# LN1's statistics a pass ahead, two experts' weight splits moved, and two record buffers in a one-core decoder layer

## The chip, the core and the metric

The kernel runs on one core of a Trainium2 chip. The metric is the device time of one execution in microseconds (us); lower is better. The engines named below are TensorE (PE), VectorE (DVE), ScalarE (ACT), GpSimd (POOL) and SyncE (SP). They run their own instruction streams and meet only at semaphores. SP, ACT and POOL issue DMAs.

## What is computed

A decoder layer on 8 batches of 256 rows of 256 numbers, in float32, with layer norms without weights:

```python
x = x + retention(layernorm(x), W_Q, W_K, W_V)        # causal, decay 0.99, one head, no softmax
x = x + cross_attention(layernorm(x), ctx, wq, wk, wv, wo_w, wo_b)
                                                      # 16 heads of 16, rotary positions, causal softmax
x = x + experts(layernorm(x), gate_w, w1, w3, w2)
# experts: top 2 of 8 by the gate's logits, weights renormalised over the two,
# each silu(x @ w1[e]) * (x @ w3[e]) @ w2[e], with 1024 hidden columns
```

## The kernel before, in words

The program has two halves. The first is a software pipeline over batches, in which each engine calls its own `body(s1, s2, s3)`. Batch s1 is in stage 1: LN1, the retention, LN2, and the projections k, v and q of the cross attention with their rotation and their split into two float16 parts. Batch s2, the one before, is in stage 2: scores, maxima, exps, weighted values. Batch s3, two before, is in stage 3: output projection, x2, LN3, the router, and its rows' records, which GpSimd scatters to the buffer `xs` in HBM, ordered by expert. `stages` (L243) writes the order out by hand, the same for every engine: two straight bodies fill the pipeline, a loop of three turns with two bodies each runs six more, and two bodies drain it.

The order inside a body is the order of each engine's queue:

- VectorE (L1222): LN1's statistics (bn_stats, bn_aggr; L1232), maximum 0, normalise to `xn`, rotate k, maxima 1 and 2, the remainder of k, maximum 3, x2 and LN3's statistics of s3, maxima 4 and 5, the decay product `a`, `x2n` of s3, x1 and LN2, the router's ranking of s3, rotate q, the remainder of q, attention (division by the sum) for head group 0, the records of s3, attention for group 1.
- GpSimd (L383): LN1's deviation (variance plus epsilon, to the power -0.5; L368 and L370), LN3's deviation and two copies of `x2n` into the records `rec`, LN2's deviation, six masks, the addition of the bias to x1, then four indirect DMAs that scatter `rec` (L414).
- TensorE (L861): ctx transposes, k, the values, xn transposes, qT, output projection, v, retention scores, the transposed maxima `mT`, K transposes (L751), retention, shifted scores e0 to e5 with the exps between them, the q projection, weighted values 0, q transposes (L751), weighted values 1; scores s0 to s5 stand between the first of these.
- ScalarE (L522): copies out of PSUM, the exps, and the rounding of k and q to float16.

There is one `rec` for each of the two choices, so `x2n` of a batch waits on VectorE until the scatters of all batches before it have landed (L1262).

The second half runs the experts over 39 slots of up to 128 rows. Every expert's float32 weights are loaded by SP into one buffer `raw_w` (`load_expert`, L285), rounded by ScalarE to a float16 part (`round_weights`, L516), and VectorE takes the remainder as a second float16 part (`rest_of_weights`, L1216). There are three parts, w1, w3 and w2, and two buffers in `wsplit`, of which the second is also the space of the exps. An expert's load waits until the part before it in `raw_w` has been split. In the kernel before, expert 0 is loaded at the start; ScalarE rounds it in the first drain body and VectorE takes its remainders at the start of the last; then SP loads expert 1, whose w1 and w3 are split after the first slot's hidden products have begun. At the end of the first half SP and ScalarE write padding records behind every expert's rows (`padding`, L257), and GpSimd waits for the scatters and this padding before it loads the first slot's rows (L425).

Of the kernel before, what the change touches and what calls it, by code (L numbers as in the profile page):

```python
# [17 lines left out]
P = 128  # L18
# [78 lines left out]
def build(nc, x, ctx, pos, w_q, w_k, w_v, wq, wk, wv, wo, wo_b, gate_w, w1, w3, w2, out):  # L97
# [3 lines left out]
    with ExitStack() as stack:  # L101
# [69 lines left out]
        rec = [sb(f"rec{c}_", [P, TB, REC]) for c in range(TOPK)]  # L171
# [5 lines left out]
        dest, dest_i = sb("dest", [P, TOPK * TB]), sb("dest_i", [P, TOPK * TB], U32)  # L177
# [56 lines left out]
        for n in ("stored", "scattered"):  # L234
            sem(n)
# [7 lines left out]
        def stages(engine, body):  # L243

            def batch(b):
                return Batch(b % 2, b, b + 1)

            body(batch(0), None, None)
            body(batch(1), batch(0), None)
            with engine.Fori(0, (B - 2) // 2) as i:  # L250
                at = [Batch(k % 2, 2 * i + k, engine.snap(engine.to_reg(2 * i + (k + 1)))) for k in range(4)]
                body(at[2], at[1], at[0])
                body(at[3], at[2], at[1])
            body(None, batch(B - 1), batch(B - 2))
            body(None, None, batch(B - 1))
# [63 lines left out]
        def _(pool):  # L319
# [30 lines left out]
            for c in range(TOPK):  # L350
                link(nc.gpsimd.memset(rec[c][:, :, D + 2:REC], 0.0))
# [9 lines left out]
            pool.dma_start(xs[PADROW:PADROW + P, :], padrec[:]).then_inc(S["scattered"], 16)  # L361
# [21 lines left out]
            def body(s1, s2, s3):  # L383
                if s1:
                    deviation("ln1", s1, ag[s1.par], ve[s1.par], rs[s1.par])
                if s3:
# [4 lines left out]
                    for c in range(TOPK):  # L391
                        last = nc.gpsimd.tensor_copy(rec[c][:, :, 0:D], x2n[:])
# [12 lines left out]
                if s3:  # L405
# [5 lines left out]
                    for c in range(TOPK):  # L411
                        for j in range(TB):
                            col = c * TB + j
                            pool.indirect_dma_start(  # L414
                                out=xs, out_offset=bass.IndirectOffsetOnAxis(ap=dest_i[:, col:col + 1], axis=0),
                                in_=rec[c][:, j, :], in_offset=None).then_inc(S["scattered"], 16)
# [4 lines left out]
            pool.wait_ge(S["scattered"], 16 + 16 * TOPK * TB * B)  # L421
# [46 lines left out]
        def _(act):  # L468
# [53 lines left out]
            def body(s1, s2, s3):  # L522
# [115 lines left out]

            act.wait_ge(S["pv1_ps"], B)
            for part, ready in enumerate(("w1_ready", "w3_ready")):  # L640
                act.wait_ge(S[ready], 2 * 16)
                round_weights(wsplit[:, 2 * WSIZE + part * KB * F:2 * WSIZE + (part + 1) * KB * F], part)
# [18 lines left out]
        def _(pe):  # L661
# [199 lines left out]
            def body(s1, s2, s3):  # L861
# [188 lines left out]
        def _(dve):  # L1050
# [143 lines left out]
            def records(bt):  # L1194
# [4 lines left out]
                V.tensor_copy(rec[0][:, :, D + 1], w_first[:])  # L1199
                V.tensor_tensor(rec[1][:, :, D + 1], w_first[:], ex[:], ALU.mult)  # L1200
                for ch in range(TOPK):
                    numbers = tok[:, TB * bt.b:TB * (bt.b + 1)] if isinstance(bt.b, int) else tok[:, bass.ds(TB * bt.b, TB)]
                    last = V.tensor_copy(rec[ch][:, :, D].bitcast(I32), numbers)
# [8 lines left out]
                V.tensor_copy(dest_i[:], dest[:]).then_inc(S["dest_i"], 1)  # L1212
# [9 lines left out]
            def body(s1, s2, s3):  # L1222
                if not s1 and not s2:

                    for part in range(WPARTS):
# [200 lines left out]
```

## Time and profile before

| | |
|---|---|
| runs of the kernel | 748.36, 737.81, 741.01 us; median 741.01 |
| profiled execution | 737.28 us |
| its span, first to last instruction | 735.7 us |
| mean granted TensorE clock | 0.944 of full speed |

A granted clock of 1.00 is 2.4 GHz, one of 0.50 is 1.2 GHz. In the timelines a row is a run of equal instructions: start in us, time in us, engine, line and operation, what it writes and reads, how often, and in brackets the idle time of the engine before it and what released it. "Ends" are start plus time. The pipeline takes the span up to about 342 us, the drain's last part goes to about 374 us, and the expert slots fill the rest.

### The profile page before, as it was taken

The page shows a single profiled execution, that of the slowest core. Times are in us where ns is not written, and L with a number is a line of the kernel's source. Part 1 is how long each engine was busy: PE and PEld are TensorE (multiplying, and loading weights), DVE is VectorE, ACT ScalarE, POOL GpSimd, SP SyncE. Part 2 cuts the span into 40 slices and gives each one's busy share as a digit, 9 for nine tenths or more (in the row PEclk, how much of TensorE's full clock was granted, in tenths as well). Part 3 has the DMA queues.
Part 4 walks back from the last instruction along what each step waited for, and adds up shares of the span by engine and source line. Part 5 has one row for each costly group of instructions (what it writes and reads, how often), then busy time and mean ns, then how long its engine had stood idle before and what let it go on. Part 6 is the DMA issues. An engine that isn't in the chain of part 4 may idle for free.

```text
span 735.7 us, 20210 instructions
## 1 busy us (share of the span) xinstructions
PE 633.8 (86%) x7760; PEld 518.1 (70%) x7761; DVE 433.7 (59%) x817; ACT 276.7 (38%) x322; POOL 213.5 (29%) x267
## 2 busy tenths in 40 slices
PE   4779998989898989884178999999999999999993
PEld 3556766666666666542167888898888889889892
DVE  7255878678786878847535553735447354643331
ACT  2325453435344444630043433425343252522220
POOL 5102234343424252434211132222222223222222
PEclk9979999999999999966579999999999999999999
DMA  8300010101010000004414251434315243112110
GB/s 268 105 0 31 1 45 30 44 31 43 29 43 29 14 29 14 29 16 140 158 46 178 61 174 33 138 86 127 98 34 175 49 136 90 28 27 33 29 27 9
DMA packets 32197, 49.18 MB, mean 67 GB/s; under 512 B 4289, under 2 KB 25665, under 8 KB 32161
## 3 DMA queue, kind: packets, MB, share of 16 engines
q1 hardware_dynamic: 20192, 31.87, 12.5%
q0 software_dynamic: 9216, 14.19, 9.4%
q10 hardware_dynamic: 2752, 2.63, 1.0%
q8 instruction: 23, 0.38, 0.2%
q14 instruction: 14, 0.11, 0.0%
HBM read 36.93 MB, written 12.67 MB: 67 GB/s over the span
## 4 chain that ended last, share of the span: by engine, by line
PE 64%; DVE 15%; issue 7%; ACT 4%; POOL 4%; DMA 3%; SPq 1%; DVEq 1%; ACTq 0%; POOLq 0%
PE psum L976 25%; PE psum L987 14%; PE psum L714 5%; PE psum L804 5%; DVE m L1163 3%; POOL xs L414 3%; DVE wsplit L1219 2%; DVE rden L1170 2%; PE psum L782 2%; PE psum L787 2%; PE psum L700 2%; PE psum L751 1%; PE psum L705 1%; PE psum L845 1%; ACT wsplit L519 1%
## 5 line engine op out<-in xcount | busy, mean ns | idle before, releaser
L976 PE MATMUL psum<-v,wsplit 128*128 128x128 f16 x2496 | 145.5, 220 | 0.3 <-issue 0.3
L976 PEld LDWEIGHTS psum<-v,wsplit 128*128 128x128 f16 x2496 | 142.9, 99 | 1.8 <-issue 0.8
L1339 DVE TENSOR_TENSOR est<-psum,est 128x1024 f32<-128x1024 f32 x39 | 47.7, 1223 | 115.1 <-PE psum L976 114.9
L439 POOL DMA_INDIRECT out_dram<-x,meta x39 | 62.0, 1590 | 130.6 <-DVE x L1380 122.7
L987 PE MATMUL psum<-wsplit,KS 128*128 128x256 f16 x624 | 72.5, 273 | 11.3 <-issue 7.6
L593 ACT ACTIVATE est<-psum 128x1024 f32<-128x1024 f32 x39 | 39.9, 1024 | 105.2 <-PE psum L976 105.2
L976 PE MATMUL psum<-xn,wsplit 128*128 128x128 f16 x1248 | 73.7, 221 | 2.7 <-issue 1.6
L987 PEld LDWEIGHTS psum<-wsplit,KS 128*128 128x128 f16 x624 | 58.9, 98 | 23.8 <-issue 17.3
L976 PEld LDWEIGHTS psum<-xn,wsplit 128*128 128x128 f16 x1248 | 71.5, 99 | 5.5 <-issue 5.2
L1219 DVE SCALAR_TENSOR_TENSOR wsplit<-raw_w,wsplit 128x2048 f32 (+1 forms) x24 | 54.2, 2289 | 21.8 <-ACT wsplit L519 14.9
L433 POOL DMA_DIRECT2D xrec<-xs x41 | 23.7, 578 | 144.3 <-issue 137.4
L1163 DVE TENSOR_REDUCE m<-psum 128x4 bf16<-128x1024 f32 (+1 forms) x48 | 57.1, 1215 | 5.8 <-PE psum L770 5.7
L329 POOL TENSOR_SCALAR_AFFINE_SELECT wsplit<-wsplit 128x512 f32<-128x512 f32 (+1 forms) x48 | 40.6, 852 | 45.0 <-ACT wsplit L495 45.0
L495 ACT ACTIVATE wsplit<-psum 128x1024 f32<-128x1024 f32 x48 | 48.1, 1020 | 11.3 <-PE psum L787 10.1
L600 ACT ACTIVATE KS<-est 128x1024 f16<-128x1024 f32 x26 | 27.4, 1053 | 59.8 <-DVE est L1339 59.8
L519 ACT ACTIVATE wsplit<-raw_w 128x2048 f32 (+1 forms) x24 | 44.9, 1905 | 11.9 <-PE psum L987 9.1
L414 POOL DMA_INDIRECT xs<-rec_,dest_i x32 | 35.9, 1122 | 38.0 <-DVE dest_i L1212 30.7
L1343 DVE TENSOR_TENSOR KS<-est,KS 128x1024 f16<-128x1024 f32 x26 | 31.8, 1223 | 22.5 <-ACT KS L600 22.5
L368 POOL TENSOR_SCALAR ve<-ag 128x2 f32<-128x2 f32 x24 | 5.4, 224 | 128.0 <-DVE ag L1122 127.8
L987 PE MATMUL psum<-wsplit,QS 128*128 128x256 f16 x312 | 36.2, 273 | 5.5 <-issue 3.7
L804 PE MATMUL psum<-wsplit,vpad 128*32 128x128 f32 (+1 forms) x512 | 35.4, 340 | 4.3 <-ACT wsplit L495 4.1
L987 PEld LDWEIGHTS psum<-wsplit,QS 128*128 128x128 f16 x312 | 29.5, 98 | 11.8 <-issue 8.5
(213 smaller groups left out, 1003.9 us busy)
## 6 DMA issues: line engine op xcount, KB each, us to landing
raw_w<-in_L_ffn_w_dram SPq DMA_DIRECT2D x24, 1024.0 KB, 5.3
xrec<-xs POOLq DMA_DIRECT2D x42, 130.0 KB, 2.4
cin<-in_ctx_dram SPq DMA_DIRECT2D x8, 256.0 KB, 2.7
xin<-in_x_dram SPq DMA_DIRECT2D x8, 256.0 KB, 2.9
out_dram<-x ACTq DMA_DIRECT2D x8, 256.0 KB, 2.2
out_dram<-x,meta POOLq DMA_INDIRECT x39, 3.8
xs<-padrec ACTq DMA_DIRECT2D x4, 130.0 KB
xs<-padrec SPq DMA_DIRECT2D x4, 130.0 KB
```

The lines of the kernel that those rows point to most:

```text
L329: return nc.gpsimd.affine_select(out=t, in_=t, pattern=pattern, compare_op=op, fill=fill, base=base_, channel_multiplier=cm)
L414: pool.indirect_dma_start(out=xs, out_offset=bass.IndirectOffsetOnAxis(ap=dest_i[:, col:col + 1], axis=0), in_=rec[c][:, j, :], in_offset= ...
L439: pool.indirect_dma_start(out=out_rows, out_offset=bass.IndirectOffsetOnAxis(ap=meta[k % UNROLL][:, 0:1].bitcast(U32), axis=0), in_=yw[k % ...
L495: nc.scalar.activation(dst, src, ACT.Exp, scale=SCALE).then_inc(exp_ready[u], 1)
L519: nc.scalar.activation(dst, raw_w[:, at], ACT.Copy, scale=WSCALE).then_inc(S["up_hi" if part < UP_PARTS else "down_hi"], 1)
L593: nc.scalar.activation(su[:], ring[2 * k % TURNS][:, :], ACT.Silu, scale=1.0 / WSCALE).then_inc(S["su"], 1)
L804: last = nc.tensor.matmul(r[o:o + QUAD, at + kb * P:at + T], value, exps[:, e0:e0 + T - kb * P], start=(i == 0 and kb == 0 and at == 0), s ...
L976: last = nc.tensor.matmul(r[:, f * P:(f + 1) * P], w, rows_[:, kb, :], start=(kb == 0 and n == 0), stop=(kb == KB - 1 and n == 2))
L987: last = nc.tensor.matmul(ring[3][:, BANK:BANK + D], rows_[:, f, :], w, start=(f == 0 and n == 0), stop=(f == FB - 1 and n == 2))
L1163: V.tensor_reduce(dst, place(f"s{u}", bt.par).rearrange("p (o i k) -> p o i k", o=2, k=nk), AX.X, ALU.max).then_inc(S["m"], 1)
L1219: V.scalar_tensor_tensor(lo, raw_w[:, at], WSCALE, hi, ALU.mult, ALU.subtract).then_inc(S["up_split" if part < UP_PARTS else "down_split"], 1)
L1339: V.tensor_tensor(h[:], ring[(2 * k + 1) % TURNS][:, :], su[:], ALU.mult).then_inc(S["h"], 1)
```

## The change

- `stages` passes each body a fourth batch, s0, the one after s1. The loop has two turns in place of three, and the bodies of the last two batches are written out straight.
- VectorE takes LN1's statistics of s0 after the ranking of s3 and before the rotation of q; GpSimd computes LN1's deviation of s0 after the masks and before the bias. A body begins with `normalise` to xn on VectorE. Only the first batch's statistics stay where they were.
- Expert 0's weights are split in the second body (s1 and s2, no s3): ScalarE rounds part 0 after the rounding of k, part 1 after the copy of qT, part 2 after the copies of K; VectorE takes the remainders before maximum 4, before x1, and before the statistics of s0.
- Expert 1's w1 and w3 are rounded by ScalarE at the start of the last drain body; VectorE takes one remainder at that body's start and the other after `x2n`. They no longer stand in the experts' half. SP's program is unchanged, but its waits on the splits end at other times.
- `rec` and `dest_i` have two buffers by the batch's parity, with a semaphore `scattered` each. `x2n` waits for the scatters of the batches of its own parity, and for GpSimd's copies of the batch before. The padding row in HBM is written by two DMAs of half the partitions, one on each semaphore.

```diff
+            body(batch(0), None, None, batch(1))
+            body(batch(1), batch(0), None, batch(2))
+            with engine.Fori(0, (B - 4) // 2) as i:
+                at = [Batch(k % 2, 2 * i + k, engine.snap(engine.to_reg(2 * i + (k + 1)))) for k in range(5)]
+                body(at[2], at[1], at[0], at[3])
+                body(at[3], at[2], at[1], at[4])
+            body(batch(B - 2), batch(B - 3), batch(B - 4), batch(B - 1))
+            body(batch(B - 1), batch(B - 2), batch(B - 3), None)
+            body(None, batch(B - 1), batch(B - 2), None)
+            body(None, None, batch(B - 1), None)
...
+        def in_first_expert_body(s1, s2, s3):
+            return s1 and s2 and not s3
...
@@ GpSimd
-            pool.dma_start(xs[PADROW:PADROW + P, :], padrec[:]).then_inc(S["scattered"], 16)
+            for par in range(2):
+                at = par * P // 2
+                pool.dma_start(xs[PADROW + at:PADROW + at + P // 2, :], padrec[at:at + P // 2, :]).then_inc(scattered[par], 16)
...
-                if s1:
+                if s1 and s1.first:
                     deviation("ln1", s1, ag[s1.par], ve[s1.par], rs[s1.par])
...
                     for u in range(SU):
                         mask(s2, u)
+                if s0:
+                    deviation("ln1", s0, ag[s0.par], ve[s0.par], rs[s0.par])
...
@@ ScalarE
+            def first_expert(part):
+                act.wait_ge(S[("w1_ready", "w3_ready", "w2_ready")[part]], 16)
+                round_weights(wsplit[:, part * KB * F:(part + 1) * KB * F], part)
...
-                if s2 and not s1:
-
-                    for part, ready in enumerate(("w1_ready", "w3_ready", "w2_ready")):
-                        act.wait_ge(S[ready], 16)
-                        round_weights(wsplit[:, part * KB * F:(part + 1) * KB * F], part)
+                if s3 and not s2:
+
+                    act.wait_ge(S["pv1_ps"], B)
+                    for part, ready in enumerate(("w1_ready", "w3_ready")):
+                        act.wait_ge(S[ready], 2 * 16)
+                        round_weights(wsplit[:, 2 * WSIZE + part * KB * F:2 * WSIZE + (part + 1) * KB * F], part)
                 if s1:
                     round_turned(s1, "k")
+                    if splits:
+                        first_expert(0)
                     copy_out("qT", s1, flat(qT[s1.par][:]), KB * T, "qT_sb")
+                    if splits:
+                        first_expert(1)
                     copy_out("v", s1, flat(v[s1.par][:]), TB * D, "v_sb")
...
                     copy_pairs(s1, "kst1", KS)
+                    if splits:
+                        first_expert(2)
...
@@ VectorE
+            def rows_statistics(bt):
+                dve.wait_ge(in_ready[bt.par], bt.loads)
+                statistics("ln1", bt, xin[bt.par], st[bt.par], ag[bt.par])
...
                 if not s1 and not s2:
-
-                    for part in range(WPARTS):
-                        dve.wait_ge(S["up_hi" if part < UP_PARTS else "down_hi"], part + 1 if part < UP_PARTS else 1)
-                        at = part * KB * F
-                        rest_of_weights(wsplit[:, at:at + KB * F], wsplit[:, WSIZE + at:WSIZE + at + KB * F], part)
+                    second_expert(0)
                 if s1:
                     p1 = s1.par
-                    dve.wait_ge(in_ready[p1], s1.loads)
-                    statistics("ln1", s1, xin[p1], st[p1], ag[p1])
+                    if s1.first:
+                        rows_statistics(s1)
+                    normalise("ln1", s1, xin[p1], ag[p1], rs[p1], [xn[p1]], "xn")
                 if s2:
                     maximum(s2, 0)
                 if s1:
-                    normalise("ln1", s1, xin[p1], ag[p1], rs[p1], [xn[p1]], "xn")
                     rotate(s1, "k")
...
+                if splits:
+                    first_expert(0)
                 if s2:
                     maximum(s2, 4)
                     maximum(s2, 5)
...
-                    dve.wait_ge(S["scattered"], 16 * TOPK * TB * s3.b + 16)
+                    dve.wait_ge(scattered[s3.par], 16 * TOPK * TB // 2 * (s3.b - s3.par) + 16)
+                    if not s3.first:
+                        dve.wait_ge(S["rec_rows"], s3.c - 1)
                     normalise("ln3", s3, x2, ag3, rs3, [x2n], "x2n")
+                if not s1 and not s2:
+                    second_expert(1)
+                if splits:
+                    first_expert(1)
...
                 if s3:
                     ranking(s3)
+                if splits:
+                    first_expert(2)
+                if s0:
+                    rows_statistics(s0)
                 if s1:
                     rotate(s1, "q")
...
             hidden(0, 0)
-            for part in range(UP_PARTS):
-                dve.wait_ge(S["up_hi"], UP_PARTS + part + 1)
-                at = 2 * WSIZE + part * KB * F
-                rest_of_weights(wsplit[:, at:at + KB * F], wsplit[:, WSIZE + at:WSIZE + at + KB * F], part)
             rest_of_hidden(0, 0)
```

VectorE's `first_expert(part)` and `second_expert(part)` each wait for ScalarE's rounding of the part and take one remainder.

## Rows read from the trace of the kernel before

**Rows 1.** Page: busy us (share of the span) and instructions of each engine.
```profile
PE 633.8 (86%) x7760; PEld 518.1 (70%) x7761; DVE 433.7 (59%) x817; ACT 276.7 (38%) x322; POOL 213.5 (29%) x267
```

**Rows 2.** Waits, 80 to 306 us: who <- for whom: us in total, times, longest.
```profile
PE psum L705 <- DVE xn L1130: 7.5, 5, 1.8
DVE turned L1140 <- PE psum L714: 3.3, 2, 1.7
PE psum L813 <- DVE m L1163: 2.4, 5, 0.5
```

**Rows 3.** Timeline of GpSimd, end of pass 4 and start of pass 5.
```profile
189.80 1.27 POOL L403 TENSOR_TENSOR x<-x,bias 128x512 f32<-128x512 f32 x1
...
197.47 0.96 POOL L414 DMA_INDIRECT xs<-rec_,dest_i  x1 [0.31 <-issue]
...
198.78 0.72 POOL L370 TENSOR_TENSOR rs<-ve,power 128x2 f32<-128x2 f32 x1
```

**Rows 4.** Timeline of VectorE in the same stretch.
```profile
187.65 1.22 DVE L1150 TENSOR_TENSOR split<-turned,split 128x1024 f16<-128x1024 f32 x1 [1.12 <-ACT split L506]
...
195.15 0.74 DVE L1116 BATCH_NORM_STATS2 st<-xin 128x6 f32<-128x256 f32 x2
...
196.21 1.22 DVE L1163 TENSOR_REDUCE m<-psum 128x8 bf16<-128x1024 f32 x1
```

**Rows 5.** Timeline of TensorE: first transposes of passes 4, 5, 6; q transposes of pass 4.
```profile
156.04 0.65 PE L705 MATMUL psum<-ident,cin 128*128 128x128 f32 x4 [0.36 <-issue]
...
188.98 1.05 PE L751 MATMUL psum<-ident_h,split 128*128 128x128 f16 x16
...
192.82 0.66 PE L705 MATMUL psum<-ident,cin 128*128 128x128 f32 x4
...
231.74 0.66 PE L705 MATMUL psum<-ident,cin 128*128 128x128 f32 x4 [0.33 <-issue]
```

**Rows 6.** Stretches: us, busy of PE, PEld, DVE, ACT, POOL, then PEclk, DMA, GB/s.
```profile
217.00:218.00 1.00, 1.00 (x4) 0.38 (x3) 1.00 (x3) 0.93 (x1) 0.78 (x2) 0.50 0.25 86
...
320.00:330.00 10.00, 9.72 (x92) 5.20 (x92) 3.10 (x12) 6.18 (x7) 4.72 (x6) 0.50 0.02 5
```

**Rows 7.** Timelines of pass 1 (VectorE, TensorE) and of ScalarE's rounding.
```profile
60.63 1.23 DVE L1163 TENSOR_REDUCE m<-psum 128x4 bf16<-128x1024 f32 x1 [0.68 <-PE psum L770]
...
67.01 0.40 PE L782 MATMUL psum<-QS,KS 64*128 64x128 f16 x8 [1.23 <-ACT wsplit L495]
...
72.34 0.69 DVE L1140 TENSOR_TENSOR turned<-psum,cosT 128x512 f32<-128x512 f32 x1 [3.43 <-PE psum L714]
...
304.26 5.51 ACT L519 ACTIVATE wsplit<-raw_w 128x2048 f16<-128x2048 f32 x3
```

**Rows 8.** Timelines of VectorE, TensorE and GpSimd in the drain.
```profile
339.04 6.68 DVE L1219 SCALAR_TENSOR_TENSOR wsplit<-raw_w,wsplit 128x2048 f16<-128x2048 f32 x3
345.64 0.68 DVE L1249 TENSOR_TENSOR x<-psum,x 128x512 f32<-128x512 f32 x1
...
351.88 0.73 DVE L1130 TENSOR_SCALAR x2n<-x,ag,rs 128x256 f32<-128x256 f32 x2 [4.42 <-DMA xs<-rec_,dest_i]
...
339.27 3.19 PE L714 MATMUL psum<-woT,atT 128*128 128x256 f32 x8 [3.14 <-DVE atT L1171]
...
339.21 2.96 POOL L414 DMA_INDIRECT xs<-rec_,dest_i  x1 [0.31 <-issue]
```

**Rows 9.** The chain that ended last, in the drain: start us, us, what.
```profile
344.66 7.20 DMA xs<-rec_,dest_i
...
365.40 3.17 DMA xs<-padrec
...
369.20 2.39 DMA xrec<-xs
```

**Rows 10.** The tile xrec (slot rows), all loads of the kernel.
```profile
DMA to landing us min/median/max: 2.2/2.4/3.7
```

**Rows 11.** Timeline of TensorE at the start of the experts.
```profile
388.34 0.44 PE L958 MATMUL psum<-ident,xrec 128*128 128x128 f32 x2 [1.21 <-DVE xn L1330]
```

More of the change, by code:

```diff
@@ L170, in build @@
         x2, x2n, x2nT = sb("x2", [P, TB, D]), sb("x2n", [P, TB, D]), sb("x2nT", [P, KB, T])
-        rec = [sb(f"rec{c}_", [P, TB, REC]) for c in range(TOPK)]
+        rec = [[sb(f"rec{c}_{par}", [P, TB, REC]) for par in range(2)] for c in range(TOPK)]
         lg, rank = sb("lg", [P, TB, NE]), sb("rank", [P, TB, NE])
@@ L233, in build @@
         in_ready = [sem(f"in_ready{p}") for p in range(2)]
-        for n in ("stored", "scattered"):
-            sem(n)
+        sem("stored")
+        scattered = [sem(f"scattered{p}") for p in range(2)]
         for n in ("wload", "rawload", "posload", "pool_c", "dve_c", "idents", "powers", "consts", "angles", "trig", "wT_ps", "wT_sb",
@@ L246, in batch @@
                 return Batch(b % 2, b, b + 1)
[L248 to L255, printed above, removed]
+            body(batch(0), None, None, batch(1))
[10 more added lines that the diff above has]
+            return s1 and s2 and not s3
         def padding(engine, experts):
@@ L350, in _ @@
             for c in range(TOPK):
-                link(nc.gpsimd.memset(rec[c][:, :, D + 2:REC], 0.0))
+                for par in range(2):
+                    link(nc.gpsimd.memset(rec[c][par][:, :, D + 2:REC], 0.0))
             link(nc.gpsimd.memset(onepad[:], 0.0))
@@ L360, in _ @@
             pool.wait_ge(S["padset"], 1)
-            pool.dma_start(xs[PADROW:PADROW + P, :], padrec[:]).then_inc(S["scattered"], 16)
+            for par in range(2):
+                at = par * P // 2
+                pool.dma_start(xs[PADROW + at:PADROW + at + P // 2, :], padrec[at:at + P // 2, :]).then_inc(scattered[par], 16)
             def deviation(name, bt, mv, var, out_):
@@ L381, in mask, with body @@
                 ins.then_inc(masked[u], 1)
-            def body(s1, s2, s3):
-                if s1:
+            def body(s1, s2, s3, s0):
+                if s1 and s1.first:
                     deviation("ln1", s1, ag[s1.par], ve[s1.par], rs[s1.par])
@@ L391, in body @@
                     for c in range(TOPK):
-                        last = nc.gpsimd.tensor_copy(rec[c][:, :, 0:D], x2n[:])
+                        last = nc.gpsimd.tensor_copy(rec[c][s3.par][:, :, 0:D], x2n[:])
                     last.then_inc(S["rec_rows"], 1)
@@ L414, in body @@
                             pool.indirect_dma_start(
-                                out=xs, out_offset=bass.IndirectOffsetOnAxis(ap=dest_i[:, col:col + 1], axis=0),
-                                in_=rec[c][:, j, :], in_offset=None).then_inc(S["scattered"], 16)
+                                out=xs, out_offset=bass.IndirectOffsetOnAxis(ap=dest_i[s3.par][:, col:col + 1], axis=0),
+                                in_=rec[c][s3.par][:, j, :], in_offset=None).then_inc(scattered[s3.par], 16)
             stages(pool, body)
-            pool.wait_ge(S["scattered"], 16 + 16 * TOPK * TB * B)
+            for par in range(2):
+                pool.wait_ge(scattered[par], 16 + 16 * TOPK * TB * B // 2)
             pool.wait_ge(S["stored"], 16 * B)
@@ L637, in _ @@
             silu(0, 0)
[L639 to L642, printed above, removed]
             round_hidden(0, 0)
@@ L859, in places, with body @@
                                  skip_group_check=True).then_inc(S["pre_ps"], 1)
-            def body(s1, s2, s3):
+            def body(s1, s2, s3, s0):
                 if s1:
```

24 lines of the change are left out of this document (17 added, 7 removed).

## The prediction

> **What bounds the kernel now.** I began with the page's busy times: TensorE is busy for 86% of the span [rows 1], so what can be won are its waits, and I looked for these stage by stage. I call "pass n" the body in which batch n is s1. Pass 1 is the second straight body, passes 2 to 7 are the loop's, and two drain passes follow.
>
> The second view was the list of waits from 80 to 306 us, which covers passes 2 to 7. The transposes of xn wait there five times for VectorE, 7.5 us in all, and the transposed maxima five times, 2.4 us [rows 2]. Behind the first wait stands GpSimd: it computes LN1's deviation only after the four scatters of the pass before, so that for pass 5 the deviation is there at 199.50 us [rows 3], though VectorE had the statistics at 196.21 [rows 4].
>
> The third view was the chain that ended last, in the drain. From 344 to 372 us it runs through a wait of 7.20 us for scatters, batch 7's router, the padding DMAs and the first row load [rows 9], with TensorE mostly idle. A microsecond saved there is one of the end.
>
> **LN1's statistics one pass ahead.** The two bn_stats and two bn_aggr move from the start of a pass to just before the q rotation of the pass before; GpSimd's two operations move ahead of the bias addition. That addition starts at 189.80 us in pass 4, when the masks are done [rows 3], so the deviation would stand at about 190.9, and VectorE comes to normalise xn at 195.15 [rows 4]: 4 us of cover. TensorE's wait for xn goes whole: minus 7.5 (passes 3 to 7) [rows 2]. VectorE itself saves the block (1.06) and the wait for the deviation (199.50 less 196.21 + 1.22, 2.1), and loses 1.06 again before q; so it reaches the maxima some 2 us earlier, more than the 0.5 by which each is late at most, and I take that wait too: minus 2.4 [rows 2]. The bounds of this second gain are 0 and 2.4.
>
> What is late next is q. The block costs VectorE 195.15 to 196.21, that is 1.06 us [rows 4], and nothing covers it where VectorE comes from the ranking straight to the rotation. It waited for TensorE there only twice, 3.3 us together [rows 2], in passes 3 and 5. In pass 4 the remainder of q ended at 187.65 + 1.22 = 188.87 [rows 4] and TensorE took it at 188.98 [rows 5]: no slack, so each uncovered microsecond stops TensorE ahead of the q transposes and the second half of the weighted values. Passes 2, 4 and 6 pay 1.06 each: plus 3.2. Pass 1 has 3.43 us of idle time at that place [rows 7], pass 0 has only one batch in flight, and pass 7 has no s0. The bounds are 0 and five times 1.06, 5.3.
>
> **The first expert in pass 1.** ScalarE rounds three parts (5.51/3 = 1.84 us each) [rows 7] and VectorE takes three remainders (6.68/3 = 2.23 us each) [rows 8]. Pass 1 has no s3, so there is room, but not everywhere. VectorE's part 0 stands before maxima 4 and 5, where it had 0.68 us idle [rows 7]: the maxima, and behind them the K transposes, come 2.23 - 0.68 = 1.5 us later. ScalarE's part 2 stands between the K copies and the first exp, for which TensorE waits already (1.23 us) [rows 7]: 1.84 more. Both are on one path: plus 3.4. ScalarE's parts 0 and 1 stand ahead of the copies of qT and v, which TensorE needs a product or more later: nothing (1.84 a part without that cover). VectorE's part 2 falls into the 3.43 us. The bounds are 1.84 and, with a fall of the clock in that longer wait (2.1, below), 5.5. What this takes out of the first drain pass, ScalarE's rounding at 304.26 [rows 7], ran beside TensorE's and VectorE's work: no gain there. The load of expert 1 moves to pass 5, where nothing needs it for several passes: nothing.
>
> **The drain.** Now VectorE takes three remainders from 339.04 on and only then, at 345.64, adds x2, though TensorE's projection ends at 339.27 + 3.19 = 342.46; and x2n waits 4.42 us more for batch 6's scatters [rows 8], which two record buffers make needless. Afterwards one remainder (339.1 to 341.3) precedes x2, at 342.5; with the addition (0.68) and the block of 1.06, statistics stand at 344.3. LN3's deviation still queues on GpSimd behind the scatters. Their second took 2.96 us beside the remainders [rows 8], where the usual one takes 0.96 [rows 3]. With one remainder I let the second end at 342.2 as before and the other two run at their usual pace, to 344.7. The deviation takes 1.1 (198.43 to 199.50 [rows 3]): x2n at 345.8 instead of 351.88, minus 6.1. If they stay as slow as before, the last begins at 344.66 [rows 9] and, at 2 us (between 0.96 and 2.96), GpSimd is free at 346.7 and the gain is 4.1, the lower bound; with no queue it is 6.5, the upper.
>
> That slowness touches a rule. The Trainium skill, "SBUF — State Buffer", "Who interferes with whom", has VectorE and GpSimd share a port pair as an exclusive lock: the later one is held until the other ends. By it the scatters run free once the single remainder ends, and the sum has 6.1; by the rows' bound it has 4.1.
>
> The second remainder of expert 1 follows x2n and runs while TensorE and ScalarE make the gate logits: nothing (2.23 without that cover).
>
> **Behind the drain.** Expert 1's two remainders no longer hold VectorE at the start of the experts, for which TensorE's row transposes waited 1.21 us [rows 11]: minus 1.2. But expert 2's two loads, 1 MB each, now leave right behind SP's padding. In the old drain such loads left when the first remainder was done (339.04 + 2.23, 341.3), and the last scatter was down 7.20 us after its start; the padding's last step took 3.17 and the first row load 2.39 [rows 9], while row loads over the whole kernel took 2.2 to 3.7 [rows 10]. The bounds are 0 and about 7 (4 on the padding, 3 on rows). I take 2, nearest to the row loads' own spread (1.3) and a little for the padding.
>
> **Sum:** -7.5 - 2.4 + 3.2 + 3.4 - 6.1 - 1.2 + 2.0 = -8.6. The profiled execution took 737.3 us, so 728.7. The median of the runs lies 3.7 above that execution, the slowest 11; I add half of the 3.7 and predict **730.5 us**, 1.4% under the median.
>
> **Rivals.** Each time has the same half of 3.7 in it.
> A. The drain's gain goes to the weight loads: padding and first rows land as late as the scatter did, 7 instead of 2. For it speaks the 7.20; against it, that SP's padding is ahead of the loads in their own queue. 735.5 us, chance 0.18. It is also what the DMA page's rule comes to.
> B. The clock falls in more passes, and the kernel is no faster. In pass 5 the granted clock was 0.50, the lower level of 1.2 GHz, at 217 us [rows 6], and the pass took 231.74 - 192.82 = 38.9 us against 36.8 in pass 4 [rows 5]: 2.1. New waits ahead of the q transposes, and the longer one in pass 1, could bring it to the five of passes 1 to 7 without such a fall: plus 10.5, 741 us. It decides from five falls on; four leave nothing either way. Against it: TensorE's idle time shrinks in every pass but 1. Chance 0.12.
> C. The clock falls less. Passes 3 and 5 keep it (about 1.3 net, since the rotation then has no cover), and the first drain pass, on the low level from 320 to 330 us with TensorE busy 9.72 of 10 [rows 6], runs higher, which would halve that stretch: some 5 more. About 724 us, chance 0.18.
> D. As forecast, 726 to 735: chance 0.52.
>
> **Range and chances.** 722 to 739.5 holds C, D, A and a part of B. About 2% is what a measurement of this kernel can tell from no change: 726.2 and below, or above 755.8. Faster 0.2 (most of C and the edge of D), same 0.77, slower 0.03.
>
> **What would show it.** No wait of the xn transposes from pass 3 on; a wait of about 1 us ahead of the q transposes in passes 2, 4 and 6; the first exp of pass 1 over 3 us later; x2n of the last batch some 6 us sooner after the end of the weighted values, with no DMA ahead of it; expert 2's loads beside the padding's landing. The prediction falls if pass 1 costs nothing or far more, if q isn't late, or if the landing of padding and rows eats the drain's gain.

## The result, and the profile after

| | before | after |
|---|---|---|
| median of 20 runs each, us | 740.84 (737.51 to 748.99) | 735.9 (732.19 to 741.32) |
| ratio, 95% interval | 1 | 0.994 (0.9921 to 0.9958) |
| profiled execution, us (span) | 737.28 (735.7) | 735.8 (734.2) |

The change gained 4.9 us on the medians and 1.5 on the two profiled executions. The sum had 8.6, and the forecast 10.5 against the median. The interval leaves out no change, but the gain is below the 2% from which the prediction counts a kernel as faster. Cut at the same instructions, the two traces stand so (the first transposes of ctx of each pass, the first scores of the first drain pass, the end of the last weighted values, the last x2n, the first row transposes of the experts, the end):

| stage | before, us | after, us | difference | forecast |
|---|---|---|---|---|
| start to pass 1 | 45.96 | 46.30 | +0.3 | 0 |
| pass 1 | 34.75 | 42.02 | **+7.3** | +3.4 |
| passes 2 to 7 | 224.94 | 218.46 | -6.5 | -6.7 |
| first drain pass | 30.49 | 29.74 | -0.8 | 0 |
| to the last x2n | 15.74 | 10.05 | -5.7 | -6.1 |
| x2n to the first row of the experts | 19.85 | 24.43 | **+4.6** | +2.0 |
| first row to the end | 363.97 | 363.23 | -0.7 | -1.2 |

**Passes 2 to 7.** The waits of TensorE in the kernel after, 80 to 306 us (who <- for whom: us in total, times, longest), against [rows 2]:

```profile
PE psum L824 <- ACT wsplit L508: 3.9, 7, 0.6
PE psum L771 <- DVE split L1170: 1.7, 2, 0.8
PE psum L725 <- DVE base L1229: 1.1, 3, 0.5
```

The waits for xn (7.5 us) and for the maxima (2.4) are gone. New are those of the q transposes for the remainder of q (0.8 each, in passes 3 and 4) and of the next pass's first transposes for the records (1.1 in all): the statistics now stand ahead of the rotation, and what follows on VectorE is late. The mean granted clock of passes 2 to 7 is 0.98 in both kernels, so the clock has no visible part in the 6.5 us.

**Pass 1.** Timeline of TensorE in the kernel after (start, length, what, and in brackets the idle time before it and its releaser), against [rows 7]:

```profile
63.41 0.28 PE L833 MATMUL psum<-ident_b,m 128*128 128x128 bf16 x2 [1.45 <-DVE m L1183]
...
70.31 0.61 PE L802 MATMUL psum<-QS,KS 64*128 64x128 f16 x8 [3.03 <-ACT wsplit L508]
71.39 2.74 PE L720 MATMUL psum<-future,ident_b 128*128 128x512 bf16 x6
...
75.99 3.78 PE L734 MATMUL psum<-wqT,xnT 128*128 128x256 f32 x8
```

Stretches of the same kernel (busy time of PE, PEld, DVE, ACT, POOL, then PEclk, DMA, GB/s):

```profile
66.00:70.00 4.00, 1.28 (x16) 0.37 (x16) 2.65 (x9) 3.97 (x4) 0.92 (x2) 1.00 0.38 131
70.00:72.00 2.00, 1.69 (x18) 0.96 (x19) 2.00 (x2) 1.67 (x3) 1.61 (x1) 0.50 0.00 0
...
78.00:80.00 2.00, 2.00 (x9) 1.00 (x7) 0.19 (x1) 0.00 (x0) 0.00 (x0) 0.50 0.04 8
```

The two waits came as worked out: 1.45 for the maxima, and 3.03 in place of 1.23 ahead of the shifted scores, 3.25 together. But during the longer wait TensorE was busy for 1.28 of 4 us, and from 70 to 80 us the granted clock is 0.50, the lower of its two levels (1.2 GHz). The projection of q takes 3.78 us there; other eight-product projections of these traces take 1.9 to 2.1 at the full clock. So of the 7.3 us that the pass lost, 3.25 are the two waits and 4.0 the clock.

**The drain.** Timelines of VectorE and GpSimd, against [rows 8]:

```profile
339.44 2.28 DVE L1239 SCALAR_TENSOR_TENSOR wsplit<-raw_w,wsplit 128x2048 f16<-128x2048 f32 x1
343.41 0.69 DVE L1280 TENSOR_TENSOR x<-psum,x 128x512 f32<-128x512 f32 x1 [1.69 <-PE psum L734]
...
346.57 0.74 DVE L1150 TENSOR_SCALAR x2n<-x,ag,rs 128x256 f32<-128x256 f32 x2 [1.33 <-POOL rs L380]
347.22 2.28 DVE L1239 SCALAR_TENSOR_TENSOR wsplit<-raw_w,wsplit 128x2048 f16<-128x2048 f32 x1
```
```profile
339.60 2.97 POOL L426 DMA_INDIRECT xs<-rec,dest_i  x1 [0.30 <-issue]
342.87 0.96 POOL L426 DMA_INDIRECT xs<-rec,dest_i  x1 [0.30 <-issue]
344.14 0.96 POOL L426 DMA_INDIRECT xs<-rec,dest_i  x1 [0.30 <-issue]
345.40 0.22 POOL L378 TENSOR_SCALAR ve<-ag 128x2 f32<-128x2 f32 x1 [0.30 <-DVE ag L1142]
...
368.54 0.61 POOL L438 DMA_DIRECT2D xrec<-xs  x1 [7.12 <-DMA xs<-rec,dest_i]
```

The wait of 4.42 us for batch 6's scatters is gone, one remainder stands ahead of x2, and the second scatter took 2.97 us beside it, the next two 0.96. That second scatter began 0.16 us into the remainder and ended 0.85 us after it, near the 0.96 that a scatter takes alone. The exclusive lock that the prediction quoted from the Trainium skill, "SBUF — State Buffer", "Who interferes with whom", agrees with these rows. And x2n came 5.7 us sooner, near the 6.1 that go with it. The last row is the loss: batch 7's last scatter began at 360.29 and GpSimd waited 7.12 us for its landing before it could load the first row; before, 2.47. On SP's queue two 1 MB loads of expert 2 leave at the moment of that scatter (issues of the kernel after):

```profile
356.62 3.79 SPq L269 DMA_DIRECT2D xs<-padrec  x4
360.44 1.20 SPq L297 DMA_DIRECT2D raw_w<-in_L_ffn_w_dram  x2
```

**The experts.** A slot is here the time from the transposes of one block of rows to those of the next, counted from 0. Slots 2 and 3 took 5.99 and 6.45 us instead of 7.42 and 9.09, since VectorE's remainders of expert 1 are gone from there: 4.1 won. Then slots 4 and 5 lost 1.1 (9.85 and 9.48 for 9.00 and 9.21), and slots 23 and 24 lost 1.7 (9.81 and 9.37 for 8.72 and 8.77). The second loss can be read. Timelines of VectorE and GpSimd in the kernel after:

```profile
560.74 2.29 DVE L1239 SCALAR_TENSOR_TENSOR wsplit<-raw_w,wsplit 128x2048 f32 x1 [2.44 <-ACT wsplit L532]
```
```profile
561.00 3.50 POOL L452 DMA_INDIRECT out_dram<-x,meta  x1 [1.21 <-issue]
570.13 0.57 POOL L446 DMA_DIRECT2D xrec<-xs  x1 [5.64 <-issue]
```

The scatter-add of a slot takes 1.59 us; this one began 0.26 us into a remainder and took 3.50, the row load behind it left after 5.64 us instead of some 3.5, and TensorE stood 0.89 us for that row. Before, both began at 564.03 and the scatter-add took its 1.59. All the traces of this case agree: the twelve scatter-adds that began 0.18 to 0.39 us into an uncut remainder took 3.37 to 3.58 us, one that began 1.38 us into it took 2.38, and those that began with a remainder or ahead of it took their 1.59.

### The profile page after: what moved, and what is told of

Same layout as the page of the kernel before. It is cut to its first block, busy times and chain, and to the rows that moved or that the text cites. A ratio compares the mean times of both kernels' runs of the same rounds, so it can differ in the third digit from the quotient of the medians.

```text
span 734.2 us, 20169 instructions
## 1 busy us (share of the span) xinstructions
PE 636.4 (87%) x7760; PEld 519.2 (71%) x7761; DVE 437.5 (60%) x817; ACT 275.5 (38%) x322; POOL 217.0 (30%) x270
## 3 DMA queue, kind: packets, MB, share of 16 engines
HBM read 36.93 MB, written 12.67 MB: 68 GB/s over the span
## 4 chain that ended last, share of the span: by engine, by line
PE 69%; DVE 12%; issue 6%; ACT 6%; DMA 4%; POOL 2%; DVEq 1%; ACTq 0%; POOLq 0%
PE psum L996 24%; PE psum L1007 13%; PE psum L734 10%; PE psum L824 3%; PE psum L743 2%; PE psum L790 2%; DMA out_dram<-x,meta 2%; DVE rden L1190 2%; PE psum L725 2%; DVE wsplit L1239 2%; ACT wsplit L532 2%; PE psum L785 2%; PE psum L720 2%; PE psum L771 1%; PE psum L802 1%
## 5 line engine op out<-in xcount | busy, mean ns | idle before, releaser
L452 POOL DMA_INDIRECT out_dram<-x,meta x39 | 64.1, 1642 | 126.2 <-DVE x L1424 117.8
L996 PE MATMUL psum<-xn,wsplit 128*128 128x128 f16 x1248 | 71.9, 219 | 1.8 <-issue 1.8
L996 PEld LDWEIGHTS psum<-xn,wsplit 128*128 128x128 f16 x1248 | 70.0, 98 | 4.5 <-issue 4.2
L426 POOL DMA_INDIRECT xs<-rec,dest_i x32 | 34.3, 1073 | 34.2 <-DVE dest_i L1232 26.9
L1007 PE MATMUL psum<-wsplit,QS 128*128 128x256 f16 x312 | 36.2, 273 | 6.1 <-issue 4.2
```

Source lines behind the costliest of these rows:

```text
L452: pool.indirect_dma_start(out=out_rows, out_offset=bass.IndirectOffsetOnAxis(ap=meta[k % UNROLL][:, 0:1].bitcast(U32), axis=0), in_=yw[k % ...
L996: last = nc.tensor.matmul(r[:, f * P:(f + 1) * P], w, rows_[:, kb, :], start=(kb == 0 and n == 0), stop=(kb == KB - 1 and n == 2))
L1007: last = nc.tensor.matmul(ring[3][:, BANK:BANK + D], rows_[:, f, :], w, start=(f == 0 and n == 0), stop=(f == FB - 1 and n == 2))
```

## The experiments

All were made from the changed kernel, and every ratio is to the kernel before, run again beside it. Each has one trace, and times of passes and slots are from that one execution.

**Fourteen products in the wait of pass 1.**

```diff
+                    if in_first_expert_body(s1, s2, s3):
+                        warm = unit("x1nT", s1)
+                        for _ in range(14):
+                            nc.tensor.matmul(warm, ident_b[:], future[:].unsqueeze(1).broadcast_to([P, BANK // P, P]), start=True, stop=True)
                     shifted_scores(s2, 2)
...
-                    transposes("x1nT", s1, xn[s1.par], 6, "x1n")
+                    transposes("x1nT", s1, xn[s1.par], 0 if in_first_expert_body(s1, s2, s3) else 6, "x1n")
```

> The changed kernel, with one edit in pass 1: the dummy products that stand ahead of the x1n transposes run ahead of shifted scores e2 instead, and there are 14 of them in place of 6 (8 more than the other passes have, about 0.22 us each). They fill the 3.03 us in which TensorE waits for the first exp, and nothing else moves. Theory: 4 of the 7.3 us that pass 1 lost are the clock, which stood at 0.50 from 70 to 80 us because of that wait; with the wait filled the clock stays at 1.00, pass 1 takes 38 us instead of 42.0, and the time is about 732 us (4 under the changed kernel). Rival: the clock fell for another reason, or the slow stretch was VectorE's and GpSimd's: pass 1 stays at 42 us or more, the time at 736 us.

Measured: 732.32 us, ratio 0.9901 (0.9872 to 0.9929). Pass 1 took 36.72 us. The rows of that wait and the stretches behind it:

```profile
67.68 3.20 PE L944 MATMUL psum<-future,ident_b 128*128 128x512 bf16 x14
73.14 1.99 PE L734 MATMUL psum<-wqT,xnT 128*128 128x256 f32 x8 [0.37 <-ACT xnT L494]
```
```profile
66.00:70.00 4.00, 4.00 (x32) 1.81 (x31) 2.65 (x8) 3.97 (x4) 0.93 (x2) 1.00 0.37 105
70.00:72.00 2.00, 2.00 (x25) 1.07 (x22) 2.00 (x2) 2.00 (x3) 1.14 (x1) 1.00 0.15 51
...
78.00:80.00 2.00, 2.00 (x57) 1.57 (x49) 1.37 (x2) 1.26 (x2) 0.61 (x1) 1.00 0.00 0
```

ScalarE is as late as before, but TensorE is busy, the clock stays at 1.00, and the projection of q takes 1.99. The 2.0 us that are left (36.72 to 34.75) aren't the whole price of the waits, as the edit also takes away the six products ahead of the x1n transposes, which took 1.47 us in the kernel before: the two waits of 3.25 less these make 1.8. Of the 5.3 us won on the changed kernel's trace (42.02 to 36.72), 4.0 are the fall of the clock and the rest these products.

**Expert 0's splits in pass 0.**

```diff
         def in_first_expert_body(s1, s2, s3):
-            return s1 and s2 and not s3
+            return s1 and not s2
...
                     copy_pairs(s1, "kst1", KS)
                     if splits:
-                        first_expert(2)
+                        first_expert(0)
+                        first_expert(1)
...
                     copy_out("x1nT", s1, flat(xnT[s1.par][:]), KB * T, "x1nT_sb")
+                    if splits:
+                        first_expert(2)
```

VectorE's three remainders move likewise, one ahead of and two behind the rotation and remainder of q.

> The changed kernel, with the three splits of expert 0 moved from pass 1 to pass 0: ScalarE rounds parts 0 and 1 after the copies of K and part 2 after the copy of the x1n transposes; VectorE takes remainder 0 before the statistics of s0 and remainders 1 and 2 after the remainder of q. Theory: all 7.3 us that pass 1 lost come from the splits standing on its path (3.3 us of waits and 4 us of low clock behind them), and pass 0 has idle time on both engines for all of them: pass 1 takes 34.8 us, pass 0 is unchanged, the time is about 729 us. Rival: the work has to be paid wherever it stands: pass 0 takes 3 to 5 us more and the time is 732 to 734 us.

Measured: 730.53 us, ratio 0.9869 (0.9846 to 0.9893). Pass 1 took 34.74 us, as before the change; the wait ahead of the shifted scores is 1.2 again and the clock stays at 1.00. Pass 0 took 35.27 us (34.66), but that is no price of the splits: it took 33.02 to 35.27 in the kernels that have no splits there, and 33.19 in one that has them (the last but one below).

**Expert 2's loads held until two rows are transposed.**

```diff
             for e in range(2, NE):
+                if e == 2:
+                    sp.wait_ge(S["xT_ps"], 2)
                 load_expert(e)
```

> The changed kernel, with one wait more on SP: the loads of expert 2 leave only when TensorE has transposed the rows of the first two slots. Theory: these 2 MB are why the last scatters and the padding landed 7.1 us after GpSimd was through with issuing, 2.5 before the change; with them held back the first row load starts 4.6 us earlier and the time is about 731 us. Rival: the landing is slow for the scatters and the padding themselves, or the later loads are missed at the first change of expert: 736 us.

Measured: 733.25 us, ratio 0.9919 (0.9894 to 0.9944). The landing, in the timelines of GpSimd and SP's queue:

```profile
356.11 1.13 POOL L428 DMA_INDIRECT xs<-rec,dest_i  x1 [0.30 <-issue]
360.29 0.61 POOL L440 DMA_DIRECT2D xrec<-xs  x1 [3.06 <-DMA xs<-rec,dest_i]
```
```profile
352.44 3.79 SPq L269 DMA_DIRECT2D xs<-padrec  x4
365.21 0.91 SPq L297 DMA_DIRECT2D raw_w<-in_L_ffn_w_dram  x2
```

With the padding on the queue as before and the loads gone, the wait falls from 7.12 to 3.06: the loads held the scatter, not the padding. The Trainium skill, "DMA: Bandwidth & Descriptors", "Queues, rings and completion order", on packets of several queues taking turns, agrees in direction: the prediction's estimate by it was 6 on two steps, the trace shows 4.6, on the scatter alone. The collision is also moved and not gone: the row load that left at 365.64, beside the held loads, took 5.55 us, where 2.4 is the median of the kernel before [rows 10]. Slots 4, 5, 23 and 24 took 10.14, 10.92, 10.08 and 10.83 us here, 3.5 more than in the changed kernel, and the intervals of the two ratios (0.9919 and 0.994) overlap, so that the times alone don't show the gain. Slots 23 and 24 are not the holding's doing, since they took 9.3 to 10.8 in kernels without it too.

**LN1's statistics behind the remainder of q.** VectorE's `rows_statistics(s0)` moves from ahead of `rotate(s1, "q")` to behind `remainder(s1, "q")`:

```diff
-                if s0:
-                    rows_statistics(s0)
                 if s1:
                     rotate(s1, "q")
                 if s1:
                     remainder(s1, "q")
+                if s0:
+                    rows_statistics(s0)
```

> The changed kernel, with LN1's statistics of s0 moved behind the remainder of q, ahead of attention group 0. Theory: ahead of q they make the q transposes late by up to 0.84 us (seen as a wait in passes 3 and 4, covered by a low clock in 2, 5 and 6) and the end of the pass by 0.3 more; behind q they cost nothing of this, and each of passes 2 to 6 comes near to the 34.8 us of pass 7, which has no such statistics: 4 to 7 us less, 729 to 732 us. Rival: they only move the lateness to the sums and the records, so that the next pass's first transposes or xn wait instead: 735 to 737 us.

Measured: 732.53 us, ratio 0.989 (0.9852 to 0.9928). Passes 2 to 7 took 214.8 us (218.5); TensorE waited longer for the records at the end of passes instead (four waits of 0.40 to 0.72, 2.3 in all for 1.1).

**The statistics behind the records.** The same block, one place later:

```diff
                 if s3:
                     records(s3)
+                if s0:
+                    rows_statistics(s0)
                 if s2:
                     attention(s2, 1)
```

> The changed kernel with VectorE's statistics of the next batch (1.06 us) moved behind the records, just before the second group of attention, instead of just before the rotation of q. Theory: it is these 1.06 us ahead of the rotation that make q late (waits of 0.8 for the remainder and of 1.1 at the end of two passes), and behind the records VectorE has slack. Passes 2 to 6 take about 35.0 to 35.8 us each instead of 36.3 to 37.1, 5 to 7 us less together, and no wait of TensorE for the remainder of q or for the records is left over 0.5. GpSimd's deviation of LN1 then has to be done before the next pass; by the traces it needs 1.1 us and has some 6. About 730. Rival: the deviation comes after the bias addition and the scatters, as in the kernel before, and the wait of the transposes of xn is back with 1 to 2 us a pass: 734 to 740.

Measured: 731.71 us, ratio 0.9875 (0.983 to 0.9919). Passes 2 to 7 took 213.8 us. No wait for q, for the records or for xn is left over 80 to 300 us:

```profile
PE psum L824 <- ACT wsplit L508: 3.9, 7, 0.6
PE psum L725 <- issue: 0.3, 1, 0.3
```

The size was less than expected (4.6 instead of 5 to 7), since passes 2, 4 and 7 took 36.2 us where passes 5 and 6 took 34.9. It was the clock: its mean is 0.95 in these three passes and 1.00 in passes 3, 5 and 6, so one fall costs about 1.3 us. In pass 4 no wait accounts for it (stretches, as above, with the mean clock of each):

```profile
170.00:176.00 6.00, 5.92 (x53) 4.83 (x50) 5.16 (x10) 1.97 (x4) 1.35 (x3) 1.00 0.00 0
176.00:182.00 6.00, 6.00 (x58) 3.73 (x57) 3.75 (x10) 4.51 (x6) 3.55 (x7) 0.89 0.41 131
182.00:188.00 6.00, 5.49 (x45) 3.03 (x43) 4.15 (x14) 2.74 (x4) 1.25 (x2) 0.82 0.00 0
```

GpSimd's deviation was not late: the rival falls.

**w2's remainder in four pieces.**

```diff
                 dve.wait_ge(S["down_hi"], new + 1)
-                rest_of_part(at, UP_PARTS)
+                piece = KB * F // 4
+                for q in range(4):
+                    first = UP_PARTS * KB * F + q * piece
+                    ins = V.scalar_tensor_tensor(wsplit[:, bass.ds(at + WSIZE + first, piece)], raw_w[:, first:first + piece], WSCALE,
+                                                 wsplit[:, bass.ds(at + first, piece)], ALU.mult, ALU.subtract)
+                ins.then_inc(S["down_split"], 1)
```

> The changed kernel, with each remainder of w2 in the experts' loop (one VectorE operation of 2.29 us) cut into four of a quarter of the columns. In the changed kernel the scatter-add that GpSimd began at 561.00 us, 0.26 us after such a remainder, took 3.50 us where others take 1.59, and the row load behind it was late: slots 23 and 24 took 9.81 and 9.37 us where the kernel before took 8.72 and 8.77. Theory 1: GpSimd is held until the VectorE operation in progress ends. With pieces of about 0.6 us the scatter-add takes at most 2.3, slots 23 and 24 take 8.7 to 8.9 each, and the execution is 1 to 2.5 us shorter than the changed kernel (about 734). Theory 2: GpSimd stays held as long as VectorE issues such operations without a gap. Then the scatter-add still takes 3.3 to 3.6 and nothing changes; the three operations more cost under 0.3 us a time, hidden.

Measured: 735.31 us, ratio 0.9934 (0.9903 to 0.9965). The same place, VectorE and GpSimd:

```profile
556.92 3.07 DVE L1409 SCALAR_TENSOR_TENSOR wsplit<-raw_w,wsplit 128x512 f32 x4 [2.48 <-ACT wsplit L532]
```
```profile
557.25 1.83 POOL L452 DMA_INDIRECT out_dram<-x,meta  x1 [1.21 <-issue]
562.23 0.57 POOL L446 DMA_DIRECT2D xrec<-xs  x1 [3.15 <-issue]
```

The scatter-add beside the pieces took 1.83 us and slots 23 and 24 took 8.72 and 8.81: GpSimd is let in between two VectorE operations, as theory 1 has it: the scatter-add ended at 559.08, before the last piece did (559.99). That agrees with the lock of "SBUF — State Buffer", "Who interferes with whom", in the Trainium skill. The 1.7 us are on the profile; the medians (735.31 and 735.9) are too close to show them.

**The splits of both experts back at their old places.** LN1's statistics and the two sets of records are left. ScalarE and VectorE:

```diff
         def in_first_expert_body(s1, s2, s3):
-            return s1 and s2 and not s3
+            return False
...
+                if s2 and not s1:
+                    for part in range(WPARTS):
+                        first_expert(part)
...
                 if not s1 and not s2:
-                    second_expert(0)
+                    for part in range(WPARTS):
+                        first_expert(part)
...
             hidden(0, 0)
+            for part in range(UP_PARTS):
+                second_expert(part)
             rest_of_hidden(0, 0)
```

ScalarE's roundings of expert 1 move back likewise, behind the first silu of the experts.

> The changed kernel with the splits of experts 0 and 1 back at their old places: only LN1's statistics one pass ahead and the second set of records are left of the change. Theory: the splits were a net loss. Pass 1 goes back from 42.0 to about 34.8 us (minus 7.2); expert 2's loads leave later, so the scatters before the padding land in 2 to 3.5 us instead of 7.1 (minus 4); x2n of the last batch comes some 2 us later, since three remainders again stand ahead of x2 (plus 2), and the start of the experts gives back 3.8. About 6 us less than the changed kernel on the profile, 728 to 732. Rival: the splits were worth what they cost, since the drain and the start of the experts lose as much as pass 1 and the landing gain: 734 to 737.

Measured: 729.58 us, ratio 0.9868 (0.9819 to 0.9918). Pass 1 took 34.71 us, and GpSimd waited 3.06 for the last scatter. From batch 6's second scatter to x2n it is 9.60 us (331.70 to 341.30), against 12.67 before and 6.97 after: so the records in two buffers are worth 3.1 of the drain's gain and the moved remainders 2.6. The slots at the start of the experts (2 to 4) are again 7.42, 8.65, 8.91 us, and slot 5 is 9.14. Slots 23 and 24 took 10.20 and 9.36 here too, with a scatter-add 0.21 us into a remainder: that collision comes of when the two meet, and not of the moved splits as such.

**Three edits together.** Splits in pass 0, loads held, statistics behind the records, each as above.

> Three edits together: expert 0's splits in pass 0, the load of expert 2 held until the second block of rows is transposed, and the statistics of the next batch behind the records. If the three terms add up (pass 1 about 35 instead of 42, minus 7; landing minus 4; passes 2 to 6 minus 5 to 7) and the experts' half gives back 4 to 5 as it did in the runs with the first two alone, the time is 722 to 727, a ratio of 0.975 to 0.982 to the kernel before. Rival: what is won ahead of the experts is lost in the experts' half, because its weights then come too late: 729 to 733, as with one edit alone.

Measured: 722.27 us, ratio 0.9754 (0.9702 to 0.9806). Pass 1 took 35.29 us, passes 2 to 7 212.6, the landing 2.73. The terms add up ahead of the experts: their first row is at 354.7 us, 16.3 earlier than in the changed kernel. From there to the end it takes 365.5 us, 2.3 more, most of it in slots 4 and 5 (10.34 and 10.93).

**With w2's remainder in pieces as well.**

> The kernel with the three edits (expert 0's splits in pass 0, the load of expert 2 held, the statistics behind the records; 722.27 us, ratio 0.9754) and w2's remainders in the experts' loop cut into quarters as well. Theory: the scatter-add beside the remainder falls from about 3.5 to under 2.3 us and slots 23 and 24 from 9.88 and 9.28 to 8.7 to 8.8 each, since there too GpSimd is held by one long VectorE operation; 1.5 to 2 us less on the profile, 719 to 722. Rival: the collision does not matter once the slots stand elsewhere; no change, 721 to 724.

Measured: 722.03 us, ratio 0.9765 (0.9712 to 0.9818). Slots 23 and 24 took 8.72 and 8.82 as expected, but slots 17 and 18 took 9.96 and 11.04. There the row load at 498.75 left 4.51 us behind the scatter-add ahead of it (3.63 without the pieces), TensorE waited 0.79 us for the row, and the clock fell at 503.2. Why that load left late wasn't traced. So the pieces take away one collision, another delay came in this execution, and the median is unchanged.

**Splits at their old places, statistics behind the records.**

> The splits of experts 0 and 1 at their old places (729.58 us, ratio 0.9868) and the statistics behind the records: the change without the part that moves splits, mended at q. What it tells apart: whether moving the splits is worth anything where it is done without the fall of the clock. Theory 1: yes; the drain and the start of the experts then lie 2.6 and 1 to 2 us later than in the kernel with the three edits, and the time is 724 to 728. Theory 2: no, since pass 0 pays for the splits too (35.3 us instead of 34.7) and the experts' half gives the rest back: 720 to 723, like the kernel with the three edits.

Measured: 723.95 us, ratio 0.9789 (0.9739 to 0.9839). Passes 2 to 6 took 34.9 to 35.3 us each. This and 0.9754 overlap: whether moving the splits is worth anything, even where it costs no clock and no landing, isn't settled; it is at most a few us. The price in pass 0 that the second theory counts on isn't shown (33.0 to 35.3 us whether the splits stand there or not).

## Why the prediction was wrong

The time lay inside the range, but the gain on the medians was 4.9 us where the forecast had 10.5. Two steps failed: the first expert's splits in pass 1, whose term left out the fall of the clock, and expert 2's loads, whose term was mis-sized. Both are among the signs that the prediction itself named as those by which it falls. On the profiled executions the sum missed by 7.1 us, 3.9 of it in pass 1 and 2.6 in the loads. That the time itself missed by less, 5.4, is luck: half of 3.7 was added for the median, and the changed kernel's median lies only 0.1 above its profiled execution (735.9 and 735.8).

Two of the runs divide the gain. With the splits back (0.9868), LN1's statistics and the records are worth 9.8 us of 740 (6.1 to 13.4); their terms in the sum, -7.5 - 2.4 + 3.2 and the half of the drain's 6.1 that is theirs, come to 9.8. The moved splits took back what lies between 0.9868 and 0.994, about 5.3 us (1.4 to 9.2 by the two intervals); the sum had them near +1.

**LN1's statistics: right in size, not in every wait.** -6.5 for -6.7. The waits for xn and for the maxima went as forecast. But the lateness of q was forecast for passes 2, 4 and 6, and TensorE's waits ahead of the q transposes came in passes 3 and 4 (1.7 together), with 1.1 more for the records, which the sum had not. The cover that the prediction gave pass 3 was not there. Both kernels with the statistics further back (3.7 and 4.6 us less in these passes) show that the loss was real and avoidable.

**The first expert in pass 1, "plus 3.4": failed, by the clock.** The two waits were right (3.25). The clock fall was named and put into the upper bound only, at 2.1 us from pass 5 [rows 5, 6]. The table has all profiled kernels (the clock is the mean of 70 to 76 us, so that a value between 0.50 and 1.00 is a fall in a part of the stretch):

| kernel | wait ahead of the shifted scores, us | granted clock | pass 1, us |
|---|---|---|---|
| before | 1.23 | 1.00 | 34.75 |
| after | 3.03 | 0.50 | 42.02 |
| loads held | 3.03 | 0.76 | 39.33 |
| statistics behind q | 3.03 | 0.72 | 39.50 |
| w2 in pieces | 3.03 | 0.78 | 39.33 |
| statistics behind the records | 3.03 | 0.72 | 39.53 |
| wait filled with products | none | 1.00 | 36.72 |
| splits in pass 0 | 1.2 | 1.00 | 34.74 |
| splits back | 1.2 | 1.00 | 34.71 |
| three edits together | 1.2 | 1.00 | 35.29 |
| the same, w2 in pieces | 1.2 | 1.00 | 35.28 |
| splits back, statistics behind the records | 1.2 | 1.00 | 34.60 |

Five of five with the bare wait of 3.03 us fell, none of the others. The term is +4.6 to +4.8 in four of these kernels, of which 1.3 to 1.5 is the clock, and +7.3 in the changed kernel's own trace, where the fall lasted three times as long and cost 4.0. That lies above the prediction's upper bound of 5.5, the four lie inside it. How long the fall is in the 19 executions of the changed kernel without a trace isn't known. The right sum would have taken the fall as the case and not as the bound. The trace of before had an example that the prediction did not use: a wait of 4.52 us for the remainder of q at 44.28, with the granted clock at 0.69 from 46 to 52 us.

**The drain, "minus 6.1": right.** 5.7. The choice of scatters that run free after one remainder held.

**Expert 2's loads, "plus 2.0": mis-sized.** 4.6; the wait for the last scatter alone was 4.0 to 4.8 longer than before (6.50 to 7.29 for 2.47) in the six profiled kernels whose loads leave behind the padding. The bounds were 0 and 7, and the value was taken by the row loads' spread; but here two loads left at the instant of the scatter, as in the drain of before, whose 7.20 us [rows 9] was the nearer row. It lies also on the last scatter, not on the padding and the first row as the step put it: the first row load landed in 2.32 us. Rival A was this, and that its time (735.5) is what came is partly luck: its mechanism gave 2.6 of its 5 us, and pass 1 the rest.

**Behind the drain, "minus 1.2": net -0.7, by other parts.** Slots 1 to 3 won 3.8, more than the one wait in [rows 11], and later slots gave back 3.1: 1.7 by the collision of a scatter-add with a remainder, which the pieces showed, and 1.1 in slots 4 and 5. The cause of these 1.1 stays open, as the trace names no releaser ahead of them; both kernels with the splits at their old places have 8.9 to 9.2 us there, those with moved splits 9.5 to 11.0.

## What to carry to other kernels

Work moved into a stage with room on the average can lengthen one wait of TensorE, and the fall of the clock behind that wait is a price of its own, here 1.3 to 4.0 us on top of 3.25: look at the granted clock behind the longest wait of the new order, and move the work to another pass or fill the wait with products. A bulk load that is freed to go earlier can go at the instant at which small transfers on the critical path land, as here; hold it by hand until they have, and look at what it meets then. Of several parts in one change, take each out alone: here one part had more than the whole gain, and with its statistics at a better place and the others mended the kernel runs at 0.9754, which the runs don't tell from 0.9789 without the moved splits.

## What was not expected of the hardware

After the same wait of 3.03 us the clock was back within some 4 us in four executions and only after 10 in a fifth; and in one pass its mean over stretches of 6 us was 0.82 to 0.89 behind a stretch in which TensorE was busy 5.92 of 6 us. A GpSimd scatter-add that began 0.26 us into a VectorE remainder of 2.29 us took 1.9 us longer, while one that began at the same time as it took its usual 1.59; beside pieces of 0.69 us it took 1.83 to 2.11. And a scatter-add held by a whole remainder cost twice: in all twelve cases the row load behind it left 5.5 to 6.5 us after its end, where the median is 3.5 to 3.6. Why that load is late as well wasn't traced.
